# The batch loop of the second attention, run as a loop or written out eight times

**Trace summary.** How to read it: one execution, slowest core, us unless ns; L and a number is a source line. 1 busy time by engine, 2 the same in 40 slices (tenths; PEclk the granted TensorE clock), 3 DMA queues, 4 the chain that set the end, 5 groups by cost and what they waited for, 6 DMA issues and landing times.

```text
span 2146.8 us, 82157 instructions
## 1 busy us (share of the span) xinstructions
PE 1933.3 (90%) x34302; PEld 1687.2 (79%) x34302; DVE 1346.2 (63%) x5134; ACT 936.4 (44%) x3370; POOL 115.5 (5%) x189
## 2 busy tenths in 40 slices
PE   5889989989998695976689999999999999999999
PEld 3677677677675574866579989989899899898998
DVE  4566665665666107955567776676767766767664
ACT  1355445545545221223335444455454444554443
POOL 0021021021011220000000000000000000000000
PEclk9999999999999897986679999999999999999999
DMA  6000000000000471220000000000000000000000
GB/s 259 1 1 0 0 0 0 0 0 0 0 0 2 152 254 57 74 72 12 9 18 18 18 13 18 18 28 4 28 18 18 13 18 18 28 4 28 4 13 11
DMA packets 54435, 66.14 MB, mean 31 GB/s; under 512 B 4928, under 2 KB 46272, under 8 KB 53104
## 3 DMA queue, kind: packets, MB, share of 16 engines
q1 hardware_dynamic: 50608, 46.96, 6.5%
q0 software_dynamic: 3520, 14.69, 2.2%
HBM read 44.83 MB, written 16.81 MB: 29 GB/s over the span
## 4 chain that ended last, share of the span: by engine, by line
PE 46%; DVE 7%; issue 2%; ACT 1%; DMA 0%; DVEq 0%; ACTq 0%
PE ps L1339 26%; PE ps L1294 10%; PE ps L1273 10%; DVE dh L1470 1%; ACT nn L1390 1%; DVE hn L1463 1%; DVE dh L1476 1%; DVE nxt L1479 1%; DVE nxt L1482 1%; DVE tn L1447 1%; DVE rn L1459 1%; PE ps L1326 0%; DVE h L1480 0%; DVE ns L1472 0%; DVE tb L1556 0%
## 5 line engine op out<-in xcount | busy, mean ns | idle before, releaser
L1339 PE MATMUL ps<-nxt,whf 128*128 128x32 f16 x24576 | 660.5, 177 | 79.3 <-DVE nxt L1482 73.2
L1339 PEld LDWEIGHTS ps<-nxt,whf 128*128 128x128 f16 x24576 | 650.7, 96 | 99.4 <-DVE nxt L1482 88.2
L1390 ACT ACTIVATE rz<-s,sc 128x32 f32<-128x32 f32 x512 | 164.7, 322 | 469.0 <-DVE s L1447 467.8
L1273 PE MATMUL ps<-cur,w1f 128*128 128x256 f16 x2112 | 274.0, 275 | 0.0
L1294 PE MATMUL ps<-hh,w2f 128*128 128x256 f16 x2112 | 265.8, 273 | 0.0
L1294 PEld LDWEIGHTS ps<-hh,w2f 128*128 128x128 f16 x2112 | 205.6, 98 | 23.7
L1447 DVE TENSOR_REDUCE s<-ps 128x32 f32<-128x64 f32 x512 | 114.9, 224 | 165.5 <-PE ps L1339 163.3
L1273 PEld LDWEIGHTS ps<-cur,w1f 128*128 128x128 f16 x2112 | 199.5, 98 | 23.1
L965 PE MATMUL ps<-x1T,wi 128*128 x768 | 175.6, 392 | 21.4 <-DMA wi<-in_W_ih 14.1
L965 PEld LDWEIGHTS ps<-x1T,wi 128*128 128x128 f32 x768 | 150.5, 197 | 46.2 <-issue 24.0
L471 PE MATMUL ps<-kz,rot 128*128 128x256 f32 x512 | 158.0, 391 | 0.0
(11 more groups left out here) (205 smaller groups left out, 2811.2 us busy)
## 6 DMA issues: line engine op xcount, KB each, us to landing
gi_d<-stage SPq DMA_DIRECT2D x96, 128.0 KB, 1.7
gi<-gi_d SPq DMA_DIRECT2D x16, 768.0 KB, 4.9
w1f<-in_w1T POOLq DMA_DIRECT2D x4, 1408.0 KB, 8.7
xall<-in_x SPq DMA_DIRECT2D x4, 1024.0 KB, 9.1
x1T<-in_xT SPq DMA_DIRECT2D x1, 4096.0 KB, 21.9
w2f<-in_w2T POOLq DMA_DIRECT2D x8, 512.0 KB, 4.6
out<-x1T SPq DMA_DIRECT2D x8, 512.0 KB, 3.2
wi<-in_W_ih SPq DMA_DIRECT2D x1, 3072.0 KB, 11.9
```

The costliest lines, as they stand in the source:

```text
L1273: last = nc.tensor.matmul(ps[:, 6 + n % 2, 0:TT], w[:, wp, i % NHC * P:(i % NHC + 1) * P], cur[:, k, hq, :, :].rearrange("p s b -> p (s b) ...
L1339: last = nc.tensor.matmul(ps[:, bank, g * WIDE * 2 * B:(g + 1) * WIDE * 2 * B], whp[:, k, w, q, g * P:(g + 1) * P], h, start=False, stop=( ...
L1390: nc.scalar.activation(o.rearrange("p g b -> p (g b)"), i_.rearrange("p g b -> p (g b)"), func, scale=scale).then_inc(done, 1)
```

**Old kernel.**

| | before |
|---|---|
| median of 3 runs | 2149.39 us (2143.58 to 2150.28) |
| the profiled execution | 2148.9 us, span 2146.8 us |
| PE / PEld busy | 90% / 79% of the span |
| DVE / ACT / POOL busy | 63% / 44% / 5% |
| mean granted clock of TensorE | 0.947 |
| second attention | about 45 us to 716 us of the span |

**Task.**

```python
q, k, v = (proj(Wq), proj(Wk), proj(Wv))
q, k = _rope(q, k, s, d, hidden_states.dtype)
scores = jnp.einsum('bhqd,bhkd->bhqk', q, k) / math.sqrt(d)
scores = jnp.maximum(scores + causal, neg)
tmp_attn = jax.nn.softmax(scores.astype(jnp.float32), axis=-1)
tmp_sum = jnp.sum(tmp_attn, axis=-2)
_, topk_idx = jax.lax.top_k(tmp_sum, heavy_budget)      # 25 columns
...
scores = jnp.where(mask, scores, neg)                   # heavy columns or a band
probs = jax.nn.softmax(scores.astype(jnp.float32), axis=-1)
attn = jnp.einsum('bhqk,bhkd->bhqd', probs, v)
return attn @ Wo.T
```

**Change tried.** The `Fori` loop of each of the four engines becomes a Python loop. Each engine's program then holds the body seven times (POOL's: eight times) with numbers in place of the register b. No computation, tile, buffer, semaphore or transfer is different. The diff is complete:

```diff
@@ -423,7 +423,7 @@
-                with pool.Fori(0, B) as b:
+                for b in range(B):
                     pool.wait_ge(p_v, b + 1)
@@ -579,7 +579,7 @@
                 for i in range(2):
                     swap(0, i)
-                with pe.Fori(0, B - 1) as b:
+                for b in range(B - 1):
                     batch(b, True)
                 batch(B - 1, False)
@@ -645,7 +645,7 @@
                 copy_raw(0)
-                with act.Fori(0, B - 1) as b:
+                for b in range(B - 1):
                     batch(b, True)
                 batch(B - 1, False)
@@ -757,7 +757,7 @@
                 rotate(0)
-                with dve.Fori(0, B - 1) as b:
+                for b in range(B - 1):
                     batch(b, True)
                 batch(B - 1, False)
```

**Predicted.** PE's own work was taken to bound the sweeps, a chain through other engines the boundary. Register terms of 4.1 us plus 1.6 us of clock made 5.7 us, forecast as 2144.0 us; 8-in-10 range 2138 to 2151 us.

**After the run.** The kernel needs nearly the same time, 0.32% less.

The change takes 2139.69 us (median of 6 runs, 2138.70 to 2143.00) against 2148.70 us before (6 runs, 2143.58 to 2150.28). The ratio is 0.9968, with a 95% interval of 0.9953 to 0.9983: about 6.9 us faster. The forecast was 5.7 us.

What follows compares the result with a forecast made beforehand.

Steps and rivals of the forecast that it cites:

- the clock gives more: Rival: three to five low clock stretches go, another 4.9 to 8.2 us; 2137 to 2140.5 us, chance 0.31.
- a: Boundary, last addition to first scores: gap from 0.23 to 0.06 us, 0.17 us saved at six boundaries, 1.0 us.
- c: Boundary, first to second half of rotate: gap from 0.12 to 0.03 us, 0.09 us saved seven times, 0.6 us.
- d: End of second sweep, reciprocal to `En` (0.10 us) and `ET` to product (0.07 us): seven times, 1.2 us.
- b: Boundary, swap to first rotate instruction: gap from 0.21 to 0.11 us, 0.10 us saved seven times, 0.7 us.
- e: Start of the second sweep, register instructions on ACT and DVE: 0.08 us saved seven times, 0.6 us.
- The sweeps at nothing: Inside the sweeps, PE's work hides the register instructions, so removing them was priced at nothing.
- The branch at nothing: At the boundary, PE's branch of up to 0.23 us and DVE's are hidden under waits; price nothing.
- the back edge costs more: Rival: taken branches fetch code, some 1.3 us at seven back edges, 9 us saved; 2135 us, chance 0.06.
- Instruction loading at nothing: Bringing in straight code for six more iterations is hidden, as in the first iteration; price nothing.
- The slower rival: 42 more instruction packets of about 1.3 us stall their engines: 2199 us, or 2175 us with PE's alone; chance 0.07.
- The clock, one stretch fewer: In the loop, shorter PE idle time leaves one fewer stretch at 1.2 GHz: -1.6 us.

Runs made afterwards that it cites:

- ACT alone: Only ACT's and POOL's loops written out, against the kernel before: ratio 1.0009, 2146.08 us.
- added waits: The kernel before with further, already met register waits at the boundary and per head in both sweeps: ratio 1.0051, 2153.39 us.
- one-trip loops: Seven loops of one trip in place of one loop of seven on PE, ACT and DVE, against the kernel before: ratio 0.9976, 2137.62 us.
- the repeat: The changed kernel measured again without an edit, against the kernel before: ratio 0.9976, 2137.65 us.
- pairs: Two batch elements in the loop's body, three trips, the seventh and eighth straight, against the kernel before: ratio 1.0009, 2144.77 us.

**Why the prediction was right, and where it was off.**

*The size.* Forecast 5.7 us less, measured 6.9 us (3.7 to 10.1) and 5.1 us (2.4 to 7.9). The absolute time, 2144.0 us, was 4.3 us too high; the measured 2139.69 us lie inside the range for 8 in 10 (2138 to 2151 us), but below the forecast's own range of 2141 to 2149 us and in that of the rival "the clock gives more". The rival's mechanism, three to five low stretches fewer, isn't what the profile shows (4 in place of 5), and the profile puts 5.1 us of its difference behind the attention, where nothing was changed. The kernel before took 2144.0 to 2145.4 us in the later sessions and 2148.7 us here, so the absolute time moves with the session by about as much as with the change. By the stated limit of 0.3%, the first measurement falls on the "faster" side by a hair and the second on the "same" side; the chances of 0.38 and 0.53 met a change that lies on the line.

*a, c and d.* These came out to a hundredth of a microsecond or so: 0.06 us for a, 0.03 for c, 0.03 and 0.05 to 0.06 for the two parts of d, where the straight code had shown 0.06, 0.03, 0.03 and 0.05.

*b, swap to rotate.* This term was too small. The straight copy, `rotate(0)`, showed 0.11 us between the swap's end and L688, and 0.10 us was taken for the gain; in the change the gap is 0.04 us, so 0.17 us was saved. The setup is the same function but not the same state of the engines.

*e, the second sweep.* This term had the wrong sign. A gain of 0.08 us was taken, seven times. The first exponential did come 0.08 us earlier (with ACT alone, too), but the sweep had absorbed this by its second head, and with ACT straight the last head's exponentials came 0.06 us later. The stretch from `lcol` to the first addition went from 39.43 to 39.07 us. With the measured sizes of b (0.17), c (0.09), d (0.17) and ACT's loss (0.06) this is 0.37 us. With the forecast ones of b, c and d it is 0.36 us too, which is luck: the 0.07 us missing in b and the 0.06 us lost with ACT cancel. The register work is worth 3.5 us, not 4.1.

*The sweeps at nothing.* Right for the first sweep of the change: 22.70 us before and after. But the reason given, that PE's queued work hides register instructions, holds there only for as few as there are; the added waits cost 0.06 us per head in the first sweep and nothing in the second.

*The branch at nothing.* Right. The terms above leave nothing for it, seven one-trip loops keep the gain, and the body that was too long to be held showed what the branch would have cost otherwise. The rival "the back edge costs more" fails in this kernel because the body is held, not because the mechanism doesn't exist.

*Instruction loading at nothing.* Right. 6 to 10 packets per iteration, and the full-clock stretches agree to 0.02 us whichever number falls in them. The slower rival fell with it.

*The clock, one stretch fewer.* The profile has 4 in place of 5, the repeat 3, which with the forecast's price is 1.6 to 3.3 us. That idle time makes them was shown by filling it. That the shorter idle time of the change makes them fewer is only likely. The profiles line up with it: 5, 6 and 6 in kernels whose PE and DVE wait by registers in the loop (before, ACT and POOL alone, pairs), 5 and 4 with PE or DVE straight, 4, 3 and 4 with both (the change twice, one-trip loops), and 9 with waits added. But each is one execution, and the numbers of neighbours overlap. Of the idle time at the sweep's end the forecast took 0.17 us away; it went from 1.96 to 1.88 us only.

**What to carry to other kernels.**

Register work in front of a semaphore's wait cost about 0.1 us each where an engine waits with an empty queue on the chain that sets the end. Under queued work it cost nothing in the second sweep even when doubled, but in the first sweep the doubled waits did cost. Look for it at the boundaries between iterations. A copy of the same code that is already straight gives its price within 0.01 us where the engines around it are in the same state, and 0.07 us off where they aren't (term b). A loop in hardware is not slow by itself: its back edge was free as long as the body was held, and cost 3.6 us on its engine once it was not, so a half-unrolled body can lose what it gains (pairs: 1.0009). Where PE idles 2 us at a time, filling the time with unread matmuls was worth 8 us by the profile and 11 by the ratio, against 3.5 us for the register work, but only with both idle places filled: one alone was worth nothing that could be told.

**What the runs showed of the hardware that was not expected.**

- A branch back to a body that isn't held: 3.6 to 3.7 us on PE and DVE and 2.5 us on ACT (pairs), 2.9 to 3.1 us on DVE with a shorter body (added waits). Held, it took 0.2 us on PE. On PE the stall is in the branch's own record; on DVE and ACT the record stays at 0.04 to 0.07 us and the stall is the gap behind it.
- PE's body of some 1190 recorded instructions per iteration (matmuls, weight loads, register instructions) was held, twice as many were not. On DVE 282 were held and 314 not; whether the place of the body in memory has a part in it was not tested. PE's instruction packets are 16 KB, DVE's 8 KB.
- Idle time of PE of 2.3 to 2.7 us at one place, or about 2 us in three pieces, each had a stretch of 3.41 us at 1.2 GHz behind it in about every second iteration when it was the only one left (4 and 3 of 7), at a price of 1.63 us, more than half of the idle time itself.
